# Perceiver block in fp32: transposes of P and V by VectorE 32x32 blocks and quadrant DMAs, softmax scaling on ScalarE

**Profiler page.** How to read it: one execution, slowest core, us unless ns; L and a number is a source line. 1 busy time by engine, 2 the same in 40 slices (tenths; PEclk the granted TensorE clock), 3 DMA queues, 4 the chain that set the end, 5 groups by cost and what they waited for, 6 DMA issues and landing times.

```text
span 619.9 us, 9238 instructions
## 1 busy us (share of the span) xinstructions
PE 602.0 (97%) x3019; PEld 501.2 (81%) x3019; DVE 435.0 (70%) x902; ACT 285.7 (46%) x526; POOL 1.4 (0%) x6
## 2 busy tenths in 40 slices
PE   6989999999999999999999999999999999999977
PEld 4668888888888888888888888888888888888755
DVE  5799578493957839396987748385774838586787
ACT  6646263451626345263736334262634436172652
POOL 0000000000000000000000000000000000000000
PEclk9999999999999999999999999999999999999989
DMA  8855124050411405141562305151230514025250
GB/s 264 317 161 174 49 65 138 0 169 34 158 45 61 143 0 169 35 152 53 185 188 62 111 32 170 34 165 38 71 116 16 169 34 169 34 91 181 69 171 34
DMA packets 35554, 67.04 MB, mean 108 GB/s; under 512 B 4112, under 2 KB 4496, under 8 KB 35280
## 3 DMA queue, kind: packets, MB, share of 16 engines
q1 hardware_dynamic: 35248, 64.73, 32.6%
q0 software_dynamic: 288, 2.10, 0.9%
HBM read 66.28 MB, written 0.52 MB: 108 GB/s over the span
## 4 chain that ended last, share of the span: by engine, by line
PE 91%; DVE 4%; DMA 2%; ACT 1%; SPq 0%; issue 0%; DVEq 0%
PE pa L323 9%; PE pa L322 9%; PE pa L324 9%; PE pk L324 9%; PE pk L322 9%; PE pk L323 9%; PE ps L322 7%; PE ps L324 7%; PE ps L323 7%; PE pa L407 4%; PE py L322 2%; PE py L324 2%; PE py L323 2%; DMA raw<-ctx_u_dram 2%; PE pa L357 2%; PE ps L375 1%
## 5 line engine op out<-in xcount | busy, mean ns | idle before, releaser
L322 PE MATMUL pk<-ctx_hi,wk_lo 128*128 128x512 f32 x256 | 103.4, 404 | 5.5 <-DVE ctx_lo L793 5.5
L891 DVE CUSTOM_DVE_ANT_0 soft<-ps,maskt 128x512 f32<-128x512 f32 x64 | 43.8, 687 | 84.5 <-PE pa L357 74.0
L322 PE MATMUL pa<-ctx_hi,wv_lo 128*128 128x512 f32 x256 | 101.3, 396 | 0.4 <-DVE wv_lo L793 0.4
L324 PE MATMUL pk<-ctx_hi,wk_hi 128*128 128x512 f32 x256 | 101.0, 395 | 0.0
L323 PE MATMUL pk<-ctx_lo,wk_hi 128*128 128x512 f32 x256 | 100.7, 393 | 0.0
L323 PE MATMUL pa<-ctx_lo,wv_hi 128*128 128x512 f32 x256 | 100.3, 392 | 0.0
L324 PE MATMUL pa<-ctx_hi,wv_hi 128*128 128x512 f32 x256 | 100.2, 391 | 0.0
L793 DVE TENSOR_TENSOR w_lo<-raw,w_hi 128x512 fp32r<-128x512 f32 x128 | 79.8, 683 | 0.2
L611 ACT COPY soft<-pa 128x512 f32<-128x512 f32 x32 | 18.7, 584 | 125.8 <-PE pa L324 125.7
L594 ACT CAST w_hi<-raw 128x512 fp32r<-128x512 f32 x128 | 72.8, 623 | 5.6 <-DMA raw<-wq_u_dram 2.9
L322 PEld LDWEIGHTS pk<-ctx_hi,wk_lo 128*128 128x128 f32 x256 | 48.4, 189 | 15.2 <-DVE ctx_lo L793 5.5
(11 more groups left out here) (161 smaller groups left out, 1020.6 us busy)
## 6 DMA issues: line engine op xcount, KB each, us to landing
raw<-wkv_u_dram SPq DMA_DIRECT2D x64, 256.0 KB, 3.5
raw<-wq_u_dram SPq DMA_DIRECT2D x64, 256.0 KB, 3.8
raw<-wo_u_dram SPq DMA_DIRECT2D x64, 256.0 KB, 3.5
raw<-ctx_u_dram SPq DMA_DIRECT2D x32, 256.0 KB, 4.1
raw<-tab_i_dram SPq DMA_DIRECT2D x4, 258.0 KB, 4.5
maskt<-mask_dram SPq DMA_DIRECT2D x4, 256.0 KB, 5.2
ctx_hi<-tab_e_dram POOLq DMA_DIRECT2D x1, 1024.0 KB, 5.1
ctx_lo<-tab_e_dram POOLq DMA_DIRECT2D x1, 1024.0 KB, 6.9
```

Of the source, the lines that this page charges most:

```text
L322: nc.tensor.matmul(acc, st_lo, mv_hi, start=first, stop=False)
L324: return nc.tensor.matmul(acc, st_hi, mv_hi, start=False, stop=last)
L891: nc.vector.tensor_tensor_reduce(out=blk(soft, i), in0=blk(ps, i % 2), in1=blk(maskt, i % 2), scale=1.0, scalar=LOWEST, op0=ALU.add, op1=A ...
```

**Timings so far.**

| what | before |
|---|---|
| median of 3 runs | 623.81 us (623.26 to 625.09) |
| profiled execution, its span | 619.9 us |
| PE busy | 602.0 us (97%), 3019 matmuls |
| DVE busy | 435.0 us (70%) |
| ACT busy | 285.7 us (46%) |
| chain that ended last | PE 91%, DVE 4%, DMA 2%, ACT 1% |
| granted TensorE clock | full in nearly every slice |
| transposes of V (L357), of P (L407) | 128 and 256 instructions |
| a VectorE pass over 128x512 fp32 (L799, pt_lo) | 682 ns |
| weight unit, issue to landing | 3.5 to 3.8 us |

**Computes.**

```python
x = x + xattn(layernorm(x), ctx, ctx, mask, wq, wk, wv, wo)   # x: 2 x 64 x 1024, ctx: 2 x 1024 x 1024
x = x + attn(layernorm(x))                                    # autocorrelation, top 6 lags
x = x + ffn(layernorm(x))                                     # 4 LoRA experts, top 2
def xattn(query, key, value, mask, wq, wk, wv, wo):           # 32 query heads, 8 kv heads, d = 128
    q = rope(heads(query @ wq)); k = rope(heads(key @ wk)); v = heads(value @ wv)
    attn = softmax(q @ k.T / sqrt(128) + mask)
    return concat_heads(attn @ v) @ wo
```

**Modification.** V and P (all steps but the last for P) are no longer turned by TensorE. VectorE transposes each 32x32 block in place of the block, and 16 transfers from SBUF to SBUF then carry the 32-partition quadrants: those of P are issued by SyncE in its queue of weight loads (64 pieces of 1 KB each), those of V by GpSimd (32 pieces of 1 KB each). The scaling by 1/sum moves from VectorE to ScalarE. TensorE's order in a step becomes: four score blocks in four banks, K of s+1 whole, Q of s+1 (or the output projection, now of head s-1), V first half, then the weighted sums mixed with the second half of V. The weight units are split into an early and a late half. The stores `q1` and `o0` for batch 1 move to DRAM, saved and restored by GpSimd.

```diff
+            def exchange_p(s):
+                sp.wait_ge(p_tr, 2 * s + 2)
+                for a, c in moves:                       # 16 pairs
+                    sp.dma_start(soft[quad(c), :].rearrange("p (t a f) -> p t a f", t=2, a=4)[:, :, a],
+                                 tp[quad(a), c * UW:(c + 1) * UW].rearrange("p (t f) -> p t f", t=2)
+                                 ).then_inc(p_in, 16)
...
+            def exchange_v(m, again=True):
+                pool.wait_ge(vtr, KB * m + KB)
...
+                for a, c in moves:
+                    pool.dma_start(vf[quad(c), a * 2 * P:(a + 1) * 2 * P],
+                                   vt[quad(a), c * 2 * P:(c + 1) * 2 * P]).then_inc(v_in, 16)
...
             def step_0(s, at, first=False):              # TensorE
                 step = Step(s, at)
-                attend_and_k(s, step.w(0).count(0))
-                q_project(s + 1, step.w)
+                scores(s, None if first else (o_raw, s))
+                k_project(s + 1, 0, step.wk_now(1).count(1))
+                k_project(s + 1, 1)
+                q_project(s + 1, step.w_now)
                 v_project(s + 1, 0, step.wv(1).count(1))
                 q_transposes(s + 1)
-                v_project(s + 1, 1)
-                v_transposes(s + 1, 0)
+                weigh_and_v(s)        # weigh 0, 1, half of V b=1, weigh 2, 3, other half
...
             def softmax_exp(s):                          # ScalarE
...
+                for t in range(2):
+                    act.wait_ge(recip, 2 * s + t + 1)
+                    nc.scalar.mul(blk(soft, t, SK), blk(soft, t, SK), ri[:, t:t + 1]).then_inc(prob, 1)
...
+            def v_flip(m, b):                            # VectorE
+                dve.wait_ge(vproj, KB * m + b + 1)
+                nc.vector.transpose(vt.rearrange("p (c m i) -> p m c i", c=4, m=8)[:, 4 * b:4 * b + 4],
+                                    blk(pa, b).rearrange("p (m c i) -> p m c i", m=4, c=4)).then_inc(vtr, 1)
...
             def divide(s, flip=True):
                 for t in range(2):
                     dve.wait_ge(expd, 2 * s + t + 1)
                     nc.vector.reciprocal(ri[:, t:t + 1], rs[:, t:t + 1]).then_inc(recip, 1)
-                    dve.wait_ge(recip, 2 * s + t + 1)
-                    nc.vector.tensor_scalar(blk(soft, t, SK), blk(soft, t, SK), ri[:, t:t + 1], None,
-                                            ALU.mult).then_inc(prob, 1)
+                for t in range(2):
+                    if flip:
+                        dve.wait_ge(prob, 2 * s + t + 1)
+                        nc.vector.transpose(tp.rearrange("p (c t m i) -> p t m c i", c=4, t=2, m=8)[:, t],
+                                            blk(soft, t, SK).rearrange("p (m c i) -> p m c i", m=8, c=4)
+                                            ).then_inc(p_tr, 1)
...
+            def step_0(s, at):                           # VectorE
...
+                softmax(s, 0)
+                divide(s)
+                for j in range(W_LATE):
+                    unit(step.w_late(j), w_hi, w_lo, W_LATE + j)
+                rotate(s + 1, 0)
                 for j in range(WV_U):
                     unit(step.wv(j), wv_hi, wv_lo, j)
+                k_lo_next(s + 1, 0)
+                v_los(s)
+                pt_los(s, (0, 1))
+                rotate_q(s + 1)
+                rotate(s + 1, 1)
...
+                k_lo_next(s + 1, 1)
+                q_lo_0(s + 1)
                 pt_los(s, (2, 3))
+                v_flip(s + 1, 0)
...
+                    for j in range(WK_U):
+                        unit(step.wk(j), wk_hi, wk_lo, j)
+                    for j in range(W_LATE):
+                        unit(step.w_early(j), w_hi, w_lo, j)
+                v_flip(s + 1, 1)
```

More of the change, by code:

```diff
@@ L16 @@
+import itertools
 from contextlib import ExitStack
@@ L258, in _ @@
                 load_pro(FIRST_WK1 + i, wkv_u[1, i])
-            with sp.Fori(0, HKV - 2) as s:
+            for i in range(W_LATE):
+                load_pro(FIRST_WK1 + WK_U + i, wq_u[1, i])
+            with sp.Fori(0, LAST0) as s:
                 step = Step(s, 0)
-                load_w(step, wq_u, s + 1)
+                load_w_late(step, wq_u, s + 1)
                 load_wv(step, s + 1)
+                exchange_p(s)
                 load_wk(step, s + 2)
-            step = Step(HKV - 2, HKV - 2)
-            load_w(step, wq_u, HKV - 1)
+                load_w_early(step, wq_u, s + 2)
+            step = Step(LAST0, LAST0)
+            load_w_late(step, wq_u, HKV - 1)
             load_wv(step, HKV - 1)
+            exchange_p(LAST0)
             load_wk(step, 0)
             for i in range(CH):
-                load_unit(Unit(CTX1 + i), ctx_u[1, i])
+                load_unit(step.ctx(i), ctx_u[1, i])
             step = Step(HKV - 1, HKV - 1)
-            for i in range(CH):
-                load_unit(step.w(i), ctx_u[1, CH + i])
             load_wv(step, 0)
+            for i in range(4):
+                load_unit(step.ctx(i), ctx_u[1, CH + i])
+            exchange_p(HKV - 1)
+            for i in range(4, CH):
+                load_unit(step.ctx(i), ctx_u[1, CH + i])
             load_wk(step, 1)
@@ L277, in _ @@
             load_mask(1)
-            with sp.Fori(HKV, STEPS - 2) as s:
-                step = Step(s, HKV)
-                load_w(step, wo_u, s - HKV)
+            step = Step(HKV, HKV)
+            load_wv(step, 1)
+            load_wk(step, 2)
+            exchange_p(HKV)
+            load_w_early(step, wo_u, 0)
+            with sp.Fori(HKV + 1, STEPS - 2) as s:
+                step = Step(s, HKV + 1)
                 load_wv(step, s - HKV + 1)
+                load_w_late(step, wo_u, s - HKV - 1)
+                exchange_p(s)
                 load_wk(step, s - HKV + 2)
+                load_w_early(step, wo_u, s - HKV)
             step = Step(STEPS - 2, STEPS - 2)
-            load_w(step, wo_u, HKV - 2)
             load_wv(step, HKV - 1)
-            load_w(Step(STEPS - 1, STEPS - 1), wo_u, HKV - 1)
+            load_w_late(step, wo_u, HKV - 3)
+            exchange_p(STEPS - 2)
+            load_w_early(step, wo_u, HKV - 2)
+            step = Step(STEPS - 1, STEPS - 1)
+            load_w_late(step, wo_u, HKV - 2)
+            for j in range(W_U):
+                load_unit(step.w_last(j), wo_u[HKV - 1, j])
             for i in range(CH // 2):
@@ L312, in _, with save_q, save_o, restore_q @@
         def _(pool):
+            def exchange_v(m, again=True):
+                pool.wait_ge(vtr, KB * m + KB)
+                if again:
+                    pool.wait_ge(v_l, KB * m)
+                for a, c in moves:
+                    pool.dma_start(vf[quad(c), a * 2 * P:(a + 1) * 2 * P],
+                                   vt[quad(a), c * 2 * P:(c + 1) * 2 * P]).then_inc(v_in, 16)
+            def save_q(m):
+                pool.wait_ge(q_h, 2 * m + 2)
+                pool.dma_start(q_d[m], qst[:, :]).then_inc(q_saved, 16)
+            def save_o(s):
+                pool.wait_ge(o_raw, s + 1)
+                pool.dma_start(o_d[s], ost[:, :]).then_inc(o_saved, 16)
+            def restore_q(m):
+                pool.wait_ge(q_l, m)
+                pool.dma_start(qst[:, :], q_d[m - HKV]).then_inc(q_back, 16)
+            def restore_o(s):
+                pool.wait_ge(o_used, s - HKV)
+                pool.dma_start(ost[:, :], o_d[s - HKV]).then_inc(o_back, 16)
+            save_q(0)
+            exchange_v(0, again=False)
+            for s in range(HKV - 1):
+                save_q(s + 1)
+                save_o(s)
+                exchange_v(s + 1)
+            pool.wait_ge(q_saved, 16 * HKV)
+            restore_q(HKV)
+            save_o(HKV - 1)
+            exchange_v(HKV)
+            pool.wait_ge(o_saved, 16 * HKV)
+            pool.dma_start(ost[:, :], o_d[0]).then_inc(o_back, 16)
+            restore_q(HKV + 1)
+            exchange_v(HKV + 1)
+            for s in range(HKV + 1, STEPS - 1):
+                restore_o(s)
+                restore_q(s + 1)
+                exchange_v(s + 1)
+            restore_o(STEPS - 1)
             pool.wait_ge(vproj, KB * STEPS - 1)
@@ L347, in v_project @@
                     pe.wait_ge(unit_lo, wv_ready)
-                if again:
-                    pe.wait_ge(pt_l, 4 * m + b - 1)
+                if again and 0 in chunks:
+                    if b == 0:
+                        pe.wait_ge(masked, 4 * m - 1)
+                    else:
+                        pe.wait_ge(vtr, KB * m)
                 mm = project(blk(pa, b), wv_hi, wv_lo, b, chunks)
@@ L487, in _ @@
[L487 to L508, removed]
+                weigh_and_v(s)
+            step_0(0, 0, first=True)
+            with pe.Fori(1, LAST0) as s:
+                step_0(s, 1)
+            step_0(LAST0, LAST0)
+            s = HKV - 1
@@ new lines, in _, with step_1 @@
+            step, before = Step(s, s), Step(s - 1, s - 1)
+            scores(s, (o_raw, s))
```

(252 more changed lines are left out.)

328 lines of the change are left out of this document (152 added, 176 removed).

**After the run.** The edit cost 1.3% of the run time.

| | before | after |
|---|---|---|
| median | 623.53 us (621.84 to 625.09, 4 runs) | 631.01 us (628.38 to 632.10, 4 runs) |
| ratio to before, 95% interval | | 1.0126 (1.0103 to 1.0149) |
| span of the profiled execution | 619.9 us | 628.3 us (its own time 630.42 us) |

A forecast was written before the change was run, and what follows sets the result against it. TensorE was taken as the bound: 44 us leaving its queue would end the kernel near 580 us, and about 18 us charged for VectorE's in-order work behind P gave 598 us, between 578 and 630.

The forecast's parts named there:

- 1 to 1.5 us of the 3 us a step: VectorE's in-order work behind P, some 14 us, ends near 35 us against TensorE's 33 us step; charged about 18 us.
- TensorE's saving: Transposes of V and P leave TensorE's queue: about 3.1 us a step, 47 us over the steps, taken as 44 us.
- P's return: Block transposes to 9.5 us, sixteen issues 7.5 us, with landing some 11 us: P back at 20 to 21 us.
- the 0.94 us of two issues: Profile reading before the change, from which sixteen issues of P in a row were put at 7.5 us.
- The forecast loss through GpSimd: V's issues or transfers take 0.7 us and more each, VectorE stands until 24 us: step 38 us, 645 us; slower 0.17.

**Why the prediction was wrong.**

The prediction was 598 us (578 to 630) with 0.79 for faster; measured were 631.0 us against 623.5 us.

**The main cause.** SyncE issues the sixteen transfers of P one after another in the queue that also carries the weight and context loads. In the trace they take 10.2 us a step, 0.64 us each. With P moved by one transfer of the same bytes, which leaves out the placement of its quadrants and changes nothing else, the kernel took 602.0 us, so these issues cost 29 us and turn a gain of 3.4% into a loss of 1.3%.

**The step that failed.** The prediction followed P through the issues and charged "1 to 1.5 us of the 3 us a step", about 18 us in all, to VectorE's work behind P. What else stands in SyncE's queue, the loads behind P, it put at nothing, without a reason. With one transfer for P and fifteen idle ones issued behind it, so that P came early and only the loads had to wait, the kernel took 623.6 us: 21.6 of the 29 us are the loads, and the 7.4 us left are put down to P's own later return. The loads cost nothing in the ordinary steps of batch 0. They cost 4.9 us in the first step, 12.9 us in the turn of the batch and the step behind it, and 4.9 us in the five after that. At the turn of the changed kernel four context units were issued at 308.35, after P's issues had begun at 298.12, and TensorE stood 9.1 us. That step took 43.9 us against 30.1 us before, and 37.4 us with P by one transfer.

**TensorE's saving was sized rightly.** Forecast were 44 us in all, 2.9 us a step. With P by one transfer the ordinary steps were 33.6 and 33.2 us against 36.3 and 35.9 us before, 2.7 us a step, 40 us over fifteen steps, and TensorE was busy for all of 36.0 us in both.

**P's return was sized rightly, by two errors that cancelled; that was luck.** Forecast were 20 to 21 us into the step, with the first weighted sum at 24. In the step whose scores began at 435.7 the block transposes ended at 444.9 and ScalarE could start on P at 456.7, 21.0 us in, and TensorE began the first weighted sum at 24.8 us without a wait. The issues were dearer than forecast (10.2 us, not 7.5), the landing was quicker (2.1 us, not 3.5). Part of the first error is a reading: the 0.94 us of two issues reach from the start of the first to the end of the second. Each took 0.33 us and they started 0.60 us apart, so sixteen at that pace are 9.3 us, not 7.5.

**VectorE's order behind P was charged too dearly.** The prediction let VectorE's work behind P set the step and charged 18 us for it. What P's late return cost, with all the work that waits for it in order, is the 7.4 us above (9.4 us between the two kernels with idle transfers behind P and ahead of it). VectorE stood idle for 59.5 us in total, waiting for P at its rounding. With the scaling put back on VectorE, ahead of P's transfers (486.8 us busy in place of 463.3), the kernel took 631.5 us, the same; work added behind P's return was not tried. The forecast loss through GpSimd did not come either: its sixteen issues of V took 7.8 us a step, 0.49 us each, and TensorE waited 1.4 us in all for V.

**What was not forecast at all.** By the spans of the profiled executions, even with P by one transfer 21 us of TensorE's 40 did not arrive (619.9 to 600.4 us). By the step lengths of that kernel, with 2.7 us a step as the saving due, 10.0 us are missing at the turn of the batch (37.4 us), 7.3 us in the step before the last (40.4 us, after taking off the 5.6 us of the output projection moved there), 2.8 us behind the last exponential, and 0.8 us at the start. At that turn TensorE stood 6.4 us, 5.1 of them for P's rounding, and was busy for 3.6 us more than the work due, at a granted clock of 0.91. In the step before the last it stood 5.7 us ahead of the last scores. So the whole sum by spans is 40.5 us of TensorE's time saved, 20.9 us lost at the edges and 27.9 us lost to the sixteen issues: 8.3 us slower (619.9 to 628.3 us). Whether the new order of the work or P's longer way makes the losses at the edges was not separated. The prediction multiplied a gain from the middle of a loop by the number of steps; the steps at the edges have other limits. That the order of two items alone is not what costs in the step before the last was shown by a run: with the attention output rounded ahead of the weight units the time stayed at 631.6 us, and the wait moved on to the softmax. What would take these losses back was not tried further and stays open; so does an order of SyncE's queue that keeps all sixteen transfers and puts the loads ahead of them.

The Trainium skill says, in "DMA: Bandwidth & Descriptors", section "Issuing engines are not separate DMA queues", that issuing from several engines saves only the sequencer's time to initiate a DMA, "which is usually small relative to the DMA itself". Its first half agrees with the runs: issued by GpSimd, the transfers of P landed in 4.5 us at the median in place of 2.1 us, and the kernel took 630.6 us, the same. Its second half misleads for many small transfers: one of 64 KB took 0.64 us to issue and 2.1 us to land, and sixteen in a row held the queue for 10.2 us.

**What to carry to other kernels.**

- Count issues, not bytes. When transfers are added, list everything behind them in the same engine's queue and ask when each of those is needed. Here the added transfers themselves came back when forecast, and the loads behind them cost 21.6 us. Most of that fell into the first step and around the turn of the batch; the ordinary steps of batch 0 had slack for it.
- A merged row of several issues reaches from the first start to the last end. For a pace, take the distance from start to start: here 0.60 us, not 0.94 / 2.
- Replacing many small transfers by one and adding idle ones ahead of or behind it separates "what is moved is late" from "what stands behind it is late". Look at the bytes too, for the idle ones add traffic (15 MB here). Moving the transfers to another engine changes both at once.
- A saving per step is to be checked in the irregular steps too: the first, the last, and those that switch to other data. One of sixteen steps here lost more (13.8 us) than seven others gained together (11.1 us).

**What the runs showed of the hardware.**

- The time to issue did not follow the bytes. On SyncE a quadrant of P, 64 KB in pieces of 1 KB, took 0.60 us (median of 240), 0.64 us from start to start; a weight unit of 256 KB took 0.33 us, and 0.49 to 0.62 us from start to start; P's 1 MB in one transfer took 0.49 us and landed in 5.6 us. An idle transfer of 64 KB to DRAM took 0.43 us at the median: fifteen of them 6.9 to 7.9 us ahead of P's 1 MB, and 8.8 to 10.4 us behind it.
- GpSimd issued the same transfers in 0.53 us each (sixteen in 8.4 us), but they landed in 4.5 us at the median and up to 9.5 us, against 2.1 and 3.1 us from SyncE.
- A block transpose of fp32 on VectorE took 708 ns for 128x512 and 1224 ns for 128x1024, near the time of a plain pass (682 ns for 128x512). The Trainium skill, "VectorE: DVE Perf Modes", section "The three transpose paths", says that this path makes only 32x32 blocks; the sixteen transfers of this kernel are the price of that.
- After TensorE had stood 9.1 us at the turn of the batch, matmuls of 128x512 took up to 0.79 us in place of 0.39 us; the granted clock of the stretch that follows was 0.66 of full, that is, part of it at 1.2 in place of 2.4 GHz:

```profile
312.84:321.50 8.66, 5.49 (x12) 3.79 (x12) 6.62 (x11) 3.85 (x7) 0.00 (x0) 0.66 0.92 254
```
